# A shorter chain for the LayerNorm scales, and a reordered first turn, in an attention and MLP kernel

**Profiler page.** How to read it: one execution, slowest core, us unless ns; L and a number is a source line. 1 busy time by engine, 2 the same in 40 slices (tenths; PEclk the granted TensorE clock), 3 DMA queues, 4 the chain that set the end, 5 groups by cost and what they waited for, 6 DMA issues and landing times.

```text
span 1441.7 us, 35812 instructions
## 1 busy us (share of the span) xinstructions
PE 1374.8 (95%) x14208; PEld 889.3 (62%) x14208; DVE 1006.9 (70%) x2272; ACT 588.2 (41%) x1028; POOL 299.9 (21%) x542
## 2 busy tenths in 40 slices
PE   4599999999999999999999999999999999999987
PEld 2565757667575665757567575665757566575654
DVE  4877676767767676676767767686676777767663
ACT  1526154361623526163362614535163362615420
POOL 4412040310404013040300404022040401304010
PEclk8799999999999999999999999999999999999999
DMA  4000010000100000000010000000000010100000
GB/s 117 16 2 16 3 30 2 2 30 2 30 2 10 23 2 30 3 30 2 2 31 2 30 2 30 3 2 30 2 30 2 1 31 2 30 2 16 2 15 15
DMA packets 23482, 22.78 MB, mean 16 GB/s; under 512 B 4648, under 2 KB 22952, under 8 KB 23336
## 3 DMA queue, kind: packets, MB, share of 16 engines
q1 hardware_dynamic: 23072, 20.45, 4.6%
q10 hardware_dynamic: 264, 0.00, 0.0%
HBM read 12.06 MB, written 8.39 MB: 14 GB/s over the span
## 4 chain that ended last, share of the span: by engine, by line
PE 84%; DVE 7%; ACT 5%; issue 2%; DMA 1%; POOL 0%; ACTq 0%; DVEq 0%; SPq 0%; POOLq 0%
PE fring L910 29%; PE ring L868 10%; PE ring L958 9%; PE fring L922 8%; PE o_ps L987 5%; PE ring L939 5%; PE ring L1015 4%; PE s_ps L1005 3%; PE o_ps L992 3%; PE ring L968 3%; PE fring L894 2%; ACT feat L492 2%; ACT feat L505 2%; PE o_ps L894 1%; PE s_ps L894 1%
## 5 line engine op out<-in xcount | busy, mean ns | idle before, releaser
L910 PE MATMUL fring<-h,w 128*128 128x512 f16 x2048 | 465.2, 379 | 0.0
L910 PEld LDWEIGHTS fring<-h,w 128*128 128x128 f16 x2048 | 193.2, 98 | 228.4
L663 DVE TENSOR_TENSOR probs<-ring,causal 128x512 f32<-128x512 f32 x256 | 163.0, 678 | 139.0 <-PE ring L958 139.0
L367 POOL TENSOR_TENSOR rn_t<-rn 128x64 f32<-128x64 f32 x96 | 28.1, 292 | 982.4 <-DVE ssq L652 977.4
L615 DVE SCALAR_TENSOR_TENSOR h<-fring,h 128x512 f16<-128x512 f32 x192 | 131.2, 690 | 112.9 <-ACT h L436 111.2
L436 ACT ACTIVATE h<-fring 128x512 f16<-128x512 f32 x192 | 114.0, 594 | 205.7 <-PE fring L910 186.9
L868 PE MATMUL ring<-wqkv_sb,xT 128*128 128x512 f32 (+1 forms) x512 | 179.2, 498 | 4.4 <-DMA bqkv_sb<-in_bqkv 2.6
L958 PE MATMUL ring<-feat 64*128 64x128 f32 x2048 | 150.5, 286 | 19.8 <-ACT feat L505 10.1
L958 PEld LDWEIGHTS ring<-feat 64*128 64x128 f32 x2048 | 125.9, 188 | 37.5 <-issue 26.9
L769 DVE TENSOR_SCALAR feat<-ring,cst 128x512 f32<-128x512 f32 x128 | 97.8, 805 | 66.3 <-PE ring L939 66.3
L868 PEld LDWEIGHTS ring<-wqkv_sb,xT 128*128 128x128 f32 x512 | 94.1, 193 | 80.8 <-issue 71.4
(11 more groups left out here) (121 smaller groups left out, 1796.1 us busy)
## 6 DMA issues: line engine op xcount, KB each, us to landing
x_land<-in_x SPq DMA_DIRECT2D x16, 512.0 KB, 5.4
out<-y SPq DMA_DIRECT2D x16, 512.0 KB, 3.7
h<-in_k SPq DMA_DIRECT2D x1, 1024.0 KB, 8.1
wqkv_sb<-in_Wqkv SPq DMA_DIRECT2D x1, 768.0 KB, 6.4
h<-in_k SPq DMA_DIRECT2D x1, 512.0 KB, 5.9
bqkv_sb<-in_bqkv SPq DMA_DIRECT2D x1, 384.0 KB, 7.5
om<-in_omega SPq DMA_DIRECT2D x16, 16.0 KB, 3.6
wout_sb<-in_Wout SPq DMA_DIRECT2D x1, 256.0 KB, 2.5
```

Of the source, the lines that this page charges most:

```text
L663: tt(probs[:, 2 * half + odd, :, :], ring[n % RING][:, :].rearrange("p (h t) -> p h t", h=4), causal[:, :].unsqueeze(1).to_broadcast([P, 4 ...
L910: ins = mm(fring[n % F_RING][:, :], w1[:, k, m * P:(m + 1) * P], h0[:, k, part, :], start=(k + part == 0), stop=(k == HT - 1 and part == 1))
```

**Starting point.**

| What | Value |
|---|---|
| Median of 3 runs | 1443.95 us (1442.78 to 1444.1) |
| The profiled execution, own time | 1443.38 us |
| Its span | 1441.7 us |
| TensorE busy | 1374.8 us (95%) |
| VectorE busy | 1006.9 us (70%) |
| ScalarE busy | 588.2 us (41%) |
| GpSimd busy | 299.9 us (21%) |
| TensorE busy in 0 to 92 us, and in 272 to 362 us | 55.80 us of 92, and 88.88 us of 90 |
| TensorE waits for the bias bqkv before its first projection | 2.6 us |
| Chain that ended last: TensorE, VectorE, ScalarE | 84%, 7%, 5% |

**Task.**

```python
x = L0_attn_x                                    # [16, 512, 256], 16 heads of 16
x = _layernorm(x + attention(x))
x = _layernorm(x + ffn(x))

# attention: linear attention with random features, causal
qkv = x @ Wqkv + bqkv
xn = q_or_k / max(norm(q_or_k), 1e-12)           # unit vectors, per head
arg = clip(einsum('bhtd,rhdm->rbhtm', xn, omega) * sqrt(2 s) - s, -20, 20)
feat = exp(arg) / sqrt(M) * sqrt(max(quad_weights, 0))   # 64 features a head
ctx[t] = sum_{u<=t} (qf[t] . kf[u]) v[u] / max(sum_{u<=t} qf[t] . kf[u], 1e-6)
attention = ctx @ Wout + bout

# ffn: weights are +1 or -1, from booleans
h = concatenate([x, -x]);  h = s0 * (h @ W0);  h = relu(h) * 2
h = s1 * (h @ W1);         h = relu(h) * 2;    return s2 * (h @ W2)
```

**Change tried.** The scales' inverse root (`layernorm_scales`) goes from a two-step guess and three Newton steps to a one-step guess, a fitted step and one cubic step. The guess of the unit vectors' inverse norms loses its shift. The constants of the features and the gains of the MLP weights move on VectorE from the start, and from the last feature group, to between the norms and the turning of the unit vectors of the first turn. The making of the MLP weights moves from GpSimd to ScalarE, in pieces between the chunks of the first turn. The loads of k0 and of the gains are issued ahead of those of omega, and TensorE's first projection no longer waits for the bias. In every turn ScalarE takes hidden tile 5 after the exponentials of the last group, and at a turn's end the last division comes before the residual of the chunk before it. In the turn before the last the scales of the output move behind the drain of xlnT, and in the last turn ScalarE normalises half of y.

```diff
--- before.py
+++ after.py
...
+GUESS, FITTED, FACTOR = float(0x5F1FFFF9), 2.38924456, 0.703952253
+X1 = (8.0 / (3.0 * FACTOR)) ** 2
+X2 = FACTOR ** 2
 ARG_MAX = 20.0
...
 P_STEPS = 2 * 3 * 4
...
         wqkv_loaded = sem("wqkv_loaded")
+        bqkv_loaded = sem("bqkv_loaded")
         w_loaded = sem("w_loaded")
         vec_loaded = sem("vec_loaded")
+        gains_loaded = sem("gains_loaded")
         k_loaded = sem("k_loaded")
...
         SGN, SAB, SRAW, G0, G1, G1N, FINAL = 28, 31, 34, 37, 38, 39, 40
...
             sp.dma_start(wqkv_sb[:, :, :], wqkv.rearrange("(k p) n -> p k n", p=P)).then_inc(wqkv_loaded, 16)
-            sp.dma_start(bqkv_sb[:, :], bqkv.partition_broadcast(P)).then_inc(wqkv_loaded, 16)
+            sp.dma_start(bqkv_sb[:, :], bqkv.partition_broadcast(P)).then_inc(bqkv_loaded, 16)
+            for n, s in enumerate((s0, s1, s2)):
+                sp.dma_start(col(SRAW + n), s.partition_broadcast(P)).then_inc(gains_loaded, 16)
+            sp.dma_start(k0_u8, k0.rearrange("(k p) n -> p k n", p=P)).then_inc(gains_loaded, 16)
...
             sp.dma_start(bout_sb[:, :], bout.partition_broadcast(P)).then_inc(w_loaded, 16)
-            sp.dma_start(k0_u8, k0.rearrange("(k p) n -> p k n", p=P)).then_inc(k_loaded, 16)
             sp.dma_start(k1_u8, k1.rearrange("(k p) n -> p k n", p=P)).then_inc(k_loaded, 16)
             sp.dma_start(k2_u8, k2.rearrange("(k p) n -> p k n", p=P)).then_inc(k_loaded, 16)
-            for n, s in enumerate((s0, s1, s2)):
-                sp.dma_start(col(SRAW + n), s.partition_broadcast(P)).then_inc(k_loaded, 16)
...
             step(nc.gpsimd.memset(col(THREE_HALVES), 1.5))
             for t in range(TT):
...
-            def mlp_weights():
-                ts = nc.gpsimd.tensor_scalar
-                pool.wait_ge(gains_ready, KT + 3)
-                ts(w0[:, :, :], w0[:, :, :], col(G0), None, ALU.mult).then_inc(w_ready, 1)
-                ts(w1[:, :, :], k1_u8, col(G1), col(G1N), ALU.mult, ALU.add).then_inc(w_ready, 1)
-                ts(w2[:, :, :], k2_u8, 2.0, -1.0, ALU.mult, ALU.add).then_inc(w_ready, 1)
             keep(0)
-            mlp_weights()
             unit_vectors(1, P_STEPS)
...
+            def mlp_weights(some):
+                act.wait_ge(gains_ready, KT + 3)
+                act.wait_ge(k_loaded, 32)
+                for layer, k in some:
+                    if layer == 0:
+                        ins = act.activation(w0[:, k, :], w0[:, k, :], ACT.Identity, bias=col(ZERO), scale=col(G0))
+                    elif layer == 1:
+                        ins = act.activation(w1[:, k, :], k1_u8[:, k, :], ACT.Identity, bias=col(G1N), scale=col(G1))
+                    else:
+                        part = slice(k * HT // 2, (k + 1) * HT // 2)
+                        ins = act.activation(w2[:, part, :], k2_u8[:, part, :], ACT.Identity, bias=col(MINUS_ONE),
+                                             scale=2.0)
+                    ins.then_inc(w_ready, 1)
...
                 if f is None:
+                    act.wait_ge(ln_asked, 1)
+                    act.activation(col(T2), col(T1), ACT.Ln).then_inc(ln_made, 1)
                     act.wait_ge(om_ready, 1)
...
                                            ).then_inc(feat_exp, 1)
-                    if f is not None:
+                    if f is not None and g < 3:
                         hidden(2 + g, f)
...
                                            ).then_inc(feat_exp, 1)
+                if f is not None:
+                    hidden(5, f)
                 if following is not None:
...
                                     "p (g c) -> p g c", g=PAIRS), ACT.Copy).then_inc(s_copied, 1)
+                    if f is None:
+                        mlp_weights((((0, 0), (0, 1)) + tuple((1, k) for k in range(2)),
+                                     tuple((1, k) for k in range(2, 5)),
+                                     tuple((1, k) for k in range(5, 8)),
+                                     ((2, 0), (2, 1)))[c])
                     if f is not None and c in (0, 2):
                         hidden(6 + c // 2, f)
+                if a is None:
+                    act.wait_ge(ln_scaled, f + 3)
+                    for t in range(TT // 2, TT):
+                        ins = act.activation(y[:, t, :], y[:, t, :], ACT.Identity, bias=rs[:, 2, 0, t:t + 1],
+                                             scale=rs[:, 1, 0, t:t + 1])
+                        if t % 2:
+                            ins.then_inc(y_ready, 1)
             copy_in(0)
-            act.wait_ge(ln_asked, 1)
-            act.activation(col(T2), col(T1), ACT.Ln).then_inc(ln_made, 1)
             sequence(None, 0, 1)
...
-            def guess(steps, r, s, t):
-                steps.mark(ts(t.bitcast(I32), s.bitcast(I32), 1, None, ALU.logical_shift_right))
-                steps.sync()
-                return ts(r.bitcast(I32), t.bitcast(I32), -1.0, float(0x5F3759DF), ALU.mult, ALU.add)
+            def guess(r, s, magic=float(0x5F3759DF)):
+                return ts(r.bitcast(I32), s.bitcast(I32), -0.5, magic, ALU.mult, ALU.add)
-                steps.mark(guess(steps, r, s, t))
+                steps.mark(guess(r, s))
                 steps.sync()
...
                 ts(col(LO_Q), col(C2), float(np.exp(-ARG_MAX)), None, ALU.mult).then_inc(ln_asked, 1)
+                st.mark(nc.vector.memset(col(ZERO), 0.0))
+            def last_constants():
                 dve.wait_ge(ln_made, 1)
-                st.mark(nc.vector.memset(col(ZERO), 0.0))
                 st.mark(tt(col(LN_Q), col(T2), col(T0), ALU.add))
-                dve.wait_ge(k_loaded, 16 * 6)
+                dve.wait_ge(gains_loaded, 16 * 4)
...
-                guess(steps, rn[:, part, :], ssq[:, part, :], rn_t[:, part, :]).then_inc(rn_guessed, 1)
+                guess(rn[:, part, :], ssq[:, part, :]).then_inc(rn_guessed, 1)
...
                 steps.mark(ts(mean, mean, 0.5, None, ALU.mult))
-                steps.mark(stt(half_sq, half_sq, 0.25, half_sq, ALU.mult, ALU.mult))
-                steps.mark(ts(var, var, 1.0 / EMBED, LN_EPS, ALU.mult, ALU.add))
+                steps.mark(stt(half_sq, half_sq, 0.25 * X1, half_sq, ALU.mult, ALU.mult))
+                steps.mark(ts(var, var, X1 / EMBED, X1 * LN_EPS, ALU.mult, ALU.add))
                 steps.sync()
                 steps.sync()
-                steps.mark(rsqrt(steps, scale, var, scratch))
+                steps.mark(guess(scale, var, GUESS))
+                steps.mark(ts(half_sq, var, X2, None, ALU.mult))
+                steps.sync()
+                steps.mark(stt(scratch, scale, -1.0, scale, ALU.mult, ALU.mult))
+                steps.sync()
+                steps.mark(tt(scratch, scratch, var, ALU.mult))
+                steps.sync()
+                steps.mark(stt(scale, scratch, FITTED, scale, ALU.add, ALU.mult))
+                steps.sync()
+                steps.mark(tt(scratch, scale, scale, ALU.mult))
+                steps.sync()
+                steps.mark(tt(scratch, scratch, half_sq, ALU.mult))
+                steps.sync()
+                steps.mark(stt(scratch, scratch, -10.0 / 3.0, scratch, ALU.add, ALU.mult))
+                steps.sync()
+                steps.mark(stt(scale, scratch, 5.0, scale, ALU.add, ALU.mult))
                 steps.sync()
...
                             False)
+                if a is None:
+                    layernorm_scales(slice(0, 1), steps).then_inc(ln_scaled, 1)
                 if a is not None:
...
                     hidden_first(range(2, HT), f)
+                else:
+                    feature_constants()
+                    mlp_gains()
+                    last_constants()
                 if a is not None:
...
                                ).then_inc(feat_ready, 1)
-                    if f is None and g == 3:
-                        mlp_gains()
                     if f is not None:
...
                     take_sums(TT - 1, a, steps)
+                    divide(TT - 1, a, steps)
                     residual(TT - 2, a, steps)
-                    divide(TT - 1, a, steps)
                 if f is not None:
...
                     residual2(3, f, steps)
-                layernorm_scales(slice(int(f is None), 1 + int(more)), steps).then_inc(ln_scaled, 1)
+                if more or a is None:
+                    layernorm_scales(slice(int(f is None), 1 + int(more)), steps).then_inc(ln_scaled, 1)
                 if a is None:
                     dve.wait_ge(ln_scaled, f + 3)
-                    for t in range(TT):
+                    for t in range(TT // 2):
                         ins = ts(y[:, t, :], y[:, t, :], mv[:, 0, 0, t:t + 1], rs[:, 1, 0, t:t + 1],
...
             nc.vector.memset(col(SPARE + 2), 0.0).then_inc(stored, 16)
-            feature_constants()
-            dve.wait_ge(consts_made, 1)
-            dve.wait_ge(wqkv_loaded, 32)
+            dve.wait_ge(bqkv_loaded, 16)
```

(10 more changed lines are left out.)

**Effect.** Change in run time: -1.8%.

The changed kernel takes 1417.61 us, median of 4 runs (1417.53 to 1417.66), against 1444.03 us (1442.78 to 1445.61) for the kernel before beside it. The ratio is 0.9816, 95% interval 0.9804 to 0.9828: faster by 26.4 us, or 1.8%. The profiled executions have spans of 1415.7 and 1441.7 us, 26.0 us apart.

What follows compares the result with a forecast made beforehand. TensorE, busy 95% of the span, was taken to bound the kernel. First turn -9, loop -7, end -1.7 and -0.9 us were summed to about -19, so 1425 us, between 1418 and 1433.

Steps and rivals of the forecast that it cites:

- The wait for the masks behind the long clip: First turn: without GpSimd's weights the 6.74 us clip falls to some 0.2 and the multiply shortens, about 8 us back.
- The gains no longer ahead of the masks: First turn: the gains no longer stand ahead of the masks on VectorE, 2 us more gained.
- Division before the residual: First turn: dividing before the residual gives about 1 us.
- The first projection without the bias: First turn: dropping the bias from TensorE's first wait gives about 1 us.
- Constants and gains ahead of the unit vectors: First turn: some 7 us of constants ahead of the unit vectors, VectorE idle for 4.6, so a cost of about 2.
- ScalarE's pieces of weights: First turn: making the weights in pieces between ScalarE's copies costs about 1.5 us.
- Loop: 14 loop turns: the exponentials, the scales' chain and the shorter guess together give 0.5 us a turn, -7 us.
- the first hidden layer: Loop: the guess's step fewer covers TensorE's 2.8 us of waiting for o_ps.
- The banks of the next projection: Loop: three serial steps less in the scales' chain cover TensorE's 0.2 us wait for the next projection's banks.
- The hidden tile behind the exponentials: Loop: the 10.1 us score wait nearly goes, but TensorE waits for ScalarE's x copies; about 0.1 us a turn stays.
- End: End: output scales leave the path to xlnT, -1.7 us; the last chain and shared normalisation, -0.9 us.
- The masks made late by the moved tile: Loop: strongest way to slower, masks late by 0.5 us a turn more than TensorE can cover; 0.02 for slower.

**Why the prediction was wrong in size, and right in the mechanisms it named.**

The forecast was 1425 us (1418 to 1433), by -9 us in the first turn, -7 in the loop and -2.6 at the end. Measured were 1417.6 us: in the traces -12.2, -10.1 and -3.8. The direction held and each mechanism that was named was there, but all three sums were too small, and the time lies just under the range. What failed is that TensorE's clock, worth 3.9 us of the first turn, stood in no term; a term of the loop was also mis-sized, and one turn was not counted.

The main cause of the measured gain: GpSimd no longer makes the MLP weights beside VectorE's work in the first turn. In the kernel before, a clip of 16 columns took 6.74 us there and the multiply behind it 1.79; both are back at 0.18 and 0.42 us. With GpSimd's weights put back into the changed kernel the time rose by 6.7 us, to 1424.3 us, although they then ran at another place: there two clips of features took 9.34 instead of 1.16 us. With ScalarE's weights alone in the kernel before, the stretch from the first state matmuls to the next projection fell from 32.35 to 25.18 us. This is the largest single part of the 26.4 us, not most of it. Put back one at a time, the long chain of the LayerNorm scales cost 4.4 us, the two-step guess 3.6, the place of hidden tile 5 2.4, and the gains -0.9. The order of division and residual, the loads and the last two turns were not put back alone: their parts are read from the traces.

The first turn, by the starts of TensorE's instructions, in us:

| Term | Forecast | Measured |
|---|---|---|
| The wait for the masks behind the long clip | -8 | -7.2 |
| The gains no longer ahead of the masks | -2 | -2.3 |
| Division before the residual | -1 | -1.1 |
| The first projection without the bias | -1 | -1.8 |
| Constants and gains ahead of the unit vectors | +2 | +2.6 |
| ScalarE's pieces of weights | +1.5 | +1.5 |
| The clock of the matmuls behind the long wait | none | -2.2 |
| The clock of the next projection | none | -1.7 |

The forecast's terms add up to -8.5, which was written as -9, and the same terms measured are -8.3. The sum was right as far as it went.

Step that failed in the first turn: the sum left TensorE's clock out, in two places. Behind the 7.16 us of waiting, the kernel before ran its scores and the matmuls after them at a granted 0.53, in 4.28 us instead of the 2.10 that the same work took at the full clock. And its next projection was granted 0.57 from 92 to 96 us, behind 4 us in which TensorE was busy for 1.72. From the projection's start to the turning of the tokens it is 9.44 us before and 7.74 after, at the full clock. Together 3.9 us stood in no term. The clock of the projection goes with the order of the division, as far as the traces tell: the changed kernel and the five runs that keep its order leave TensorE idle for 1.2 us ahead of the last output matmuls and take 7.74 to 7.85 us, the kernel before and the run with ScalarE's weights alone in it leave it idle for 2.28 and take 9.44 and 8.73. No run put that order back alone.

The clip, GpSimd's hold on VectorE: "about 8 us back". Right. From the turned sums to the turned context VectorE took 60.22 to 70.29 us before and 58.71 to 60.86 after, 7.9 us less, and TensorE's wait of 7.2 us is gone. The long clip before ended when GpSimd's long instruction did (60.96 + 6.74 against 60.50 + 7.17 us). The Trainium skill, page "SBUF — State Buffer", section "Who interferes with whom", says that VectorE and GpSimd share a port pair, which the one that issues first keeps for its whole instruction. By it this concerns VectorE's instructions in a two-port mode, which a tensor_scalar can enter, and, against a GpSimd instruction that reads SBUF, those with two SBUF inputs. This case agrees: the clip is a tensor_scalar from SBUF to SBUF, and the multiply, which has two SBUF inputs, took 1.79 us instead of 0.42. Not everything from SBUF to SBUF was held: the reciprocal between the two, with one input, took 0.25 us with and without GpSimd beside it. Where GpSimd's weights ran beside the features, the instructions that read them in PSUM kept their 1.53 us for two.

The constants ahead of the unit vectors: "this costs about 2". Right in size: from the first projection to the first feature group it is 27.12 us instead of 24.55. The group starts only 0.8 us later (34.73 instead of 33.94), because the projection itself starts 1.8 us earlier. The cost is that of the gains: with them alone moved back it was 24.08 us, and the kernel took 1416.7 us instead of 1417.6. Their subtractions stretched two of GpSimd's steps from about 0.3 to 1.15 and 1.18 us, which lie ahead of the unit vectors. So what their move gave at the masks it took at the unit vectors, as in the forecast.

Loop: "0.5 us a turn". It was 0.73 (85.96 to 85.23 us), times 14 about 10. The term mis-sized is the first hidden layer, which in each turn waited for VectorE to free the banks of o_ps. From the listed wait, 2.8 us for 14, 0.2 us a turn was read, but the stretch fell by 0.35 us (7.26 to 6.91). A listed wait counts from the recorded end of the matmul before it, 0.38 us after its start, while the next could start 0.22 us after it, so each such wait hides 0.16 us. That the shorter guess removes it is right: with the long chain put back alone, the hidden layer stayed at 6.91 us. With the two-step guess put back alone, it rose by 0.15 us. The banks of the next projection gave 0.23 us for a forecast of 0.2, and with the long chain put back alone, exactly this came back (8.26 us a turn).

The hidden tile behind the exponentials: "only about 0.1 us a turn stays", because ScalarE's copies of x end no sooner. Right: 0.12 us a turn, and 14 new waits for the copies. With the tile put back alone the kernel took 1420.0 us, 2.4 us more: 0.12 in each turn, and 0.48 in the turn that copies nothing, which the forecast did not count apart.

End: forecast 1.7 + 0.9, measured 3.8. From the turning of the tokens in the last turn to the end it is 54.33 instead of 56.41 us, 2.1 of the 2.6. Of this the earlier xlnT gave 1.4 us (4.11 to 2.71) and what follows the first hidden layer 0.8, while that layer took 0.2 more. The other 1.7 us lie in the turn without a following one, where the forecast had no term: 0.63 in its first hidden layer (7.54 to 6.91 us), 0.48 by the moved tile, and 0.6 in the wait for the normalised tokens (2.9 to 2.3 us), which was 2.9 us again with the long chain put back.

The masks made late by the moved tile, the way to a slower kernel, did not show: the next hidden matmuls start earlier in every turn, and TensorE has no listed wait for a mask in the loop.

**What to carry to other kernels.**

Where a small VectorE instruction takes microseconds, look at what GpSimd runs at that time: moving GpSimd's long instruction to ScalarE was worth more here than shortening VectorE's own chain. Before a wait is credited in full, ask what the same engine does next: ScalarE's total work stayed, so 0.6 us of reordering gave 0.12. Count a removed wait at its place and again in the clock of the matmuls behind it. Compare a stretch from start to start rather than by its listed waits: a matmul is recorded with 0.38 us where the next can start after 0.22, so a listed wait is 0.16 us short of the delay. Where a start moves, count from the last common point: the constants here seem to cost 0.8 us by the clock time and cost 2.6.

**What the runs showed of the hardware.**

- The contention goes the other way as well: while VectorE subtracted two uint8 tiles (1.39 and 1.31 us), two of GpSimd's small multiplies took 1.15 and 1.18 us; in the run that moved these subtractions back they took 0.29 and 0.32 us.
- The granted clock differs between executions of the same work. In the window from 50 to 60 us of the first turn it was 0.83 in the changed kernel and 0.99 in the one with the hidden tile put back, whose first turn is the same program. With ScalarE's weights alone in the kernel before it was 0.67, and the executions of that kernel fell into two groups, about 1435.5 and 1440 us. The last turn's first hidden layer took 8.26 us at a granted 0.83 in one of the eight traces and 9.73 us at 0.70 in another.
- The projection of a loop turn scatters in the changed kernel. In the first thirteen of the fourteen turns it took from 7.76 to 8.34 us, while in the kernel before it lay between 8.25 and 8.29. The scatter comes with the short chain: each of the five traces that have it goes from under 7.8 to over 8.2 us, and with the long chain put back alone it lies between 8.24 and 8.29 again. Part of it is shown as waiting for nothing in the profile ("issue", 1.0 us in 4 places). Its cause stays open.
